# Self-attention: transfers within SBUF in place of permutation matmuls for the stacked query and key parts

## The edit

The placing matmuls, their matrices and their loading are gone. For every pass SyncE issues 56 transfers within SBUF (7 products x 4 heads x keys and queries), each of 16 partitions x 1024 bf16 (32 KB), from `part` to `stacked`, which now has two buffers, used in turn. TensorE still turns the maxima into rows (four 128-column matmuls a head and half), in partitions 96 to 127 of a bank; ScalarE copies the rows of two heads and VectorE those of the other two, 16 partitions each, once after the first maxima and once in the middle. The row of ones is written once by VectorE. The passes are written out on all engines instead of looped.

```diff
-        stacked = st.sb("stacked", [P, 2, HC, S], BF16)
-        place16 = st.sb("place16", [P, HC * 2 * 3, SR], BF16)
+        stacked = st.sb("stacked", [P, 2, 2, HC, S], BF16)
-        nm_row = st.sb("nm_row", [P, ST, HC, SR], BF16)
+        nm_row = st.sb("nm_row", [P, ST, HC, SLOT], BF16)
...
-                sp.dma_start(place, c.dram["part_place"]).then_inc(s["c_in"], 16)
+                def stack(it, which, ready):
+                    for j, parts in enumerate(PART_PRODUCTS):
+                        row = j * DH if j < 6 else SUMS + DH
+                        for hd in range(HC):
+                            sp.dma_start(stacked[row:row + DH, it % 2, which, hd, :],
+                                         part[SLOT * hd:SLOT * hd + DH, parts[which], which, :]).then_inc(ready, 16)
...
+                    sp.wait_ge(s["p3"], it * nU + LH)
+                    stack(it, 1, s["k_in"])
+                    sp.wait_ge(s["p3"], it * nU + nU)
+                    stack(it, 0, s["q_in"])
...
-                pool.wait_ge(s["c_in"], C_IN)
-                pool.tensor_copy(place16[:].rearrange("p a r -> p (a r)"), place)
...
-                    def stack(r):
-                        which = 1 if r < 2 * HC else 0
-                        hd, h = (r // 2, r % 2) if which else (r % HC, (r - 2 * HC) // HC)
-                        if r >= 2:
-                            pe.wait_ge(s["stacked"], it * NR + (r - 1))
-                        out = ps[0:SR, 6 + r % 2, :]
-                        for a in range(3):
-                            last = pe.matmul(out, place16[:, (hd * 2 + which) * 3 + a, :], part[:, a, which, h * 512:(h + 1) * 512],
-                                             start=(a == 0), stop=(a == 2), skip_group_check=True)
-                        if which == 0:
-                            for t in range(4):
-                                last = pe.matmul(out[:, t * P:(t + 1) * P], nm_row[:, 4 * h + t, hd, :], ident16[:],
-                                                 start=False, stop=True, skip_group_check=True)
-                        last.then_inc(s["stack"], 1)
+                    def rows(h, hd):
+                        bank = 6 + hd % 2
+                        if hd >= 2:
+                            pe.wait_ge(s["rows_dve" if hd % 2 else "rows_act"], 2 * (2 * it + h) + 1)
+                        for t in range(4):
+                            last = pe.matmul(ps[SUMS:SUMS + SLOT, bank, t * P:(t + 1) * P], nm_row[:, 4 * h + t, hd, :], ident16[:],
+                                             start=True, stop=True)
+                        last.then_inc(s["rows"], 1)
...
-                        elif m < MH - LATE:
-                            if m == ST:
-                                pe.wait_ge(s["p3"], it * nU + 2)
-                            stack(m - ST)
-                    for r in range(2 * HC - LATE, 2 * HC):
-                        stack(r)
-                    pe.wait_ge(s["p3"], it * nU + 3)
                     pe.wait_ge(s["nm"], it * 2 + 1)
-                    for q in range(HC):
-                        stack(2 * HC + q)
+                    for hd in range(HC):
+                        rows(0, hd)
                     pe.wait_ge(s["v_ready"], it + 1)
...
-                            pe.wait_ge(s["stacked"], it * NR + 3 * HC)
+                            pe.wait_ge(s["rows_act"], 2 * (2 * it) + 2)
+                            pe.wait_ge(s["rows_dve"], 2 * (2 * it) + 2)
+                            pe.wait_ge(s["k_in"], PARTS_IN * (it + 1))
+                            pe.wait_ge(s["q_in"], PARTS_IN * (it + 1))
...
+                    def take(h):
+                        for hd in (0, 2):
+                            act.wait_ge(s["rows"], HC * (2 * it + h) + hd + 1)
+                            act.activation(stacked[SUMS:SUMS + DH, it % 2, 0, hd, h * 512:(h + 1) * 512], ps[SUMS:SUMS + DH, 6, :],
+                                           ACT.Copy).then_inc(s["rows_act"], 1)
...
+                dve.memset(stacked[SUMS:SUMS + DH, :, 1], 1.0)
...
                         last.then_inc(s["nm"], 1)
+                        for hd in (1, 3):
+                            dve.wait_ge(s["rows"], HC * (2 * it + h) + hd + 1)
+                            dve.tensor_copy(stacked[SUMS:SUMS + DH, it % 2, 0, hd, h * 512:(h + 1) * 512],
+                                            ps[SUMS:SUMS + DH, 7, :]).then_inc(s["rows_dve"], 1)
```

More of the change, by code:

```diff
@@ L314 @@
 PART_PRODUCTS = ((0, 0), (1, 0), (2, 0), (0, 1), (1, 1), (0, 2), (1, 2))
-SR = len(PART_PRODUCTS) * DH + 3
 HC = 4
@@ L365, in self_attention @@
         names = ("w_in", "c_in", "x_ready", "init", "proj", "rot", "sum", "v_mm", "v_ready",
-                 "mx_mm", "mx_done", "nm", "p1", "rest", "p2", "p3", "half_mm", "half_done", "qm", "stack", "stacked", "sc", "ex", "dg", "pv", "oT_ready", "o_T", "o_done", "pv_used")
+                 "mx_mm", "mx_done", "nm", "p1", "rest", "p2", "p3", "half_mm", "half_done", "qm", "k_in", "q_in", "rows", "rows_act", "rows_dve", "sc", "ex", "dg", "pv", "oT_ready", "o_T", "o_done", "pv_used")
         s = {n: st.sem(n, primed=n in ("v_mm", "o_done",)) for n in names}
-        C_IN = 32 if rope is not None else 16
         WI = 64 if bv is not None else 48
@@ L371, in self_attention @@
         MH = HC * ST // 2
-        LATE = 3
-        NR = 4 * HC
+        PARTS_IN = 16 * HC * len(PART_PRODUCTS)
+        SUMS = 6 * DH
         LAST = B * NC4 - 1
@@ L376, in self_attention, with passes @@
         EARLY = 0
[L378 to L383, removed]
+        def passes(one):
+            for it in range(B * NC4):
+                one(it, it // NC4, it % NC4, it == LAST)
         def sums_alone(n):
             return causal_after and n < NU2 // LH and n // 2 % ST >= ST // 2
-        place = pt[:].rearrange("p a b n -> p (a b n)")[:, 0:HC * 2 * 3 * SR]
         def slot(hd):
@@ L419, in _ @@
                         sp.dma_start(bv_sb[:], bv[ci]).then_inc(s["w_in"], 16)
-                sp.wait_ge(s["c_in"], C_IN)
+                    sp.wait_ge(s["p3"], it * nU + LH)
+                    stack(it, 1, s["k_in"])
+                    sp.wait_ge(s["p3"], it * nU + nU)
+                    stack(it, 0, s["q_in"])
+                if rope is not None:
+                    sp.wait_ge(s["c_in"], 16)
                 sp.wait_ge(s["w_in"], B * NC4 * WI)
+                sp.wait_ge(s["k_in"], B * NC4 * PARTS_IN)
+                sp.wait_ge(s["q_in"], B * NC4 * PARTS_IN)
             @block.gpsimd
@@ L434, in _ @@
                 pool.tensor_tensor(upper[:], upper[:], c.lower[:], ALU.subtract)
-                pool.drain()
-                pool.wait_ge(s["c_in"], C_IN)
-                pool.tensor_copy(place16[:].rearrange("p a r -> p (a r)"), place)
                 pool.drain()
@@ L549, in scores @@
                         if kt == 0:
-                            pe.wait_ge(s["stacked"], it * NR + ((2 + qh) * HC + 2 * pr + 2))
+                            pe.wait_ge(s["rows_act"], 2 * (2 * it + qh) + pr + 1)
+                            pe.wait_ge(s["rows_dve"], 2 * (2 * it + qh) + pr + 1)
                         if sums_alone(n):
@@ L553, in scores @@
                             for e in range(2):
-                                last = pe.matmul(ps[:, 2 * pr + e, :], stacked[0:SR, 0, 2 * pr + e, t * P:(t + 1) * P],
-                                                 stacked[0:SR, 1, 2 * pr + e, S // 2:S], start=True, stop=True)
+                                last = pe.matmul(ps[:, 2 * pr + e, :], stacked[:, it % 2, 0, 2 * pr + e, t * P:(t + 1) * P],
+                                                 stacked[:, it % 2, 1, 2 * pr + e, S // 2:S], start=True, stop=True)
                             last.then_inc(s["sc"], 1)
@@ L558, in scores @@
                         for e in range(2):
-                            last = pe.matmul(ps[:, 2 * pr + e, :], stacked[0:SR, 1, 2 * pr + e, kt * P:(kt + 1) * P],
-                                             stacked[0:SR, 0, 2 * pr + e, qh * 512:(qh + 1) * 512], start=True, stop=True)
+                            last = pe.matmul(ps[:, 2 * pr + e, :], stacked[:, it % 2, 1, 2 * pr + e, kt * P:(kt + 1) * P],
+                                             stacked[:, it % 2, 0, 2 * pr + e, qh * 512:(qh + 1) * 512], start=True, stop=True)
                         last.then_inc(s["sc"], 1)
@@ L633, in one @@
                             weigh(n)
-                            pe.wait_ge(s["p3"], it * nU + nU)
                             pe.wait_ge(s["nm"], it * 2 + 2)
-                            for q in range(HC):
-                                stack(3 * HC + q)
+                            for hd in range(HC):
+                                rows(1, hd)
                         if n == MH:
@@ L647, in one @@
                     turn(1)
-                passes(pe, one)
+                passes(one)
             @block.scalar
@@ L667, in one @@
```

(24 more changed lines are left out.)

## The computation

```python
q = _apply_rope((x @ w_q.T).reshape(B, S, 16, 16), cos, sin)   # l0a
k = _apply_rope((x @ w_k.T).reshape(B, S, 16, 16), cos, sin)
scores = jnp.einsum('bqhd,bkhd->bhqk', q, k) / math.sqrt(d)
coefs = jax.nn.softmax(scores, axis=-1)
coefs = jnp.where(causal[None, None], coefs, 0.0)
...
dots = jnp.einsum('bhqd,bhkd->bhqk', q, k) * scale              # l3x_s
p = jax.nn.softmax(dots, axis=-1)
h_main = jnp.einsum('bhqk,bhkd->bhqd', p, v)
```

## The kernel as it stood

| | |
|---|---|
| median of 3 runs | 6565.43 us |
| the profiled execution's own time, and its span | 6568.09 us, 6566.1 us |
| share of the span busy: PE, DVE, ACT, POOL | 78%, 56%, 32%, 16% |
| granted TensorE clock, mean of the span | 0.914 |
| stage l0a, 60 to 960 us: busy PE, DVE, ACT, clock | 706.10, 584.15, 401.10 us, 0.93 |
| stage l3x_s, 5070 to 5800 us: busy PE, DVE, ACT, clock | 642.20, 447.83, 378.34 us, 0.98 |
| copies from PSUM to `stacked` (L674), each stage | 128 of 597 ns, 76.4 us |
| maxima (L743), each stage | 128 of 1215 ns; idle before them 1.0 us (l0a), 0.6 us (l3x_s) in all |
| value copy (L772), once a pass | 0.68 us |
| at the start of a stage, POOL before `init`: memset of `nm_row`, cast of `place16` | 3.16 us, 2.48 us |
| l0a, 220 to 228 us (steps 8 to 15 of a pass): PE busy, granted clock | 4.32 of 8 us, 1.00 |
| l0a, 228 to 235 us (right after, placing of the second half): granted clock | 0.76 |

### Profiler output for the unedited kernel

One profiled execution on the slowest core, in us unless ns is written; L12 is line 12 of the kernel. 1 busy time (PEld: TensorE's weight loads), 2 busy tenths in 40 slices (PEclk: granted clock), 3 DMA queues, 4 the chain that ended last, 5 costly groups with the idle time before them and its releaser, 6 DMA issues. The chain is left out here.

```text
span 6566.1 us, 71755 instructions
## 1 busy us (share of the span) xinstructions
PE 5090.8 (78%) x24104; PEld 3020.3 (46%) x24104; DVE 3653.6 (56%) x6113; ACT 2103.5 (32%) x3083; POOL 1022.0 (16%) x762
## 2 busy tenths in 40 slices
PE   6888777856784387678867888878778999887999
PEld 2333332223452233235656677656665333344665
DVE  5766748833336739854555556555563666553112
ACT  3444448910621310032222212222211555531111
POOL 2010100012001124352201111111111111032001
PEclk8999989978987699899989999989988999998999
DMA  1000000031000000000000000000000000001320
GB/s 37 7 4 8 4 7 1 0 121 52 3 9 16 24 18 0 4 8 35 0 11 5 1 5 5 5 5 5 5 12 13 5 5 5 4 9 68 105 90 18
DMA packets 79884, 120.75 MB, mean 18 GB/s; under 512 B 13310, under 2 KB 61770, under 8 KB 78344
## 3 DMA queue, kind: packets, MB, share of 16 engines
q1 hardware_dynamic: 75016, 108.86, 5.0%
q0 software_dynamic: 4608, 8.44, 0.4%
HBM read 101.77 MB, written 19.66 MB: 18 GB/s over the span
## 5 line engine op out<-in xcount | busy, mean ns | idle before, releaser
L1158 PE MATMUL l0x_rho<-l0x_z,l0x_sel 128*77 128x512 f32 x616 | 302.8, 616 | 76.3 <-DVE l0x_z L1122 67.4
L1093 ACT ACTIVATE l0x_h<-l0x_feT,l0x_txb 128x1024 f32 x308 | 329.1, 1138 | 23.5 <-DVE l0x_z L1122 23.3
L693 ACT ACTIVATE l3x_s_pt<-l3x_s_ps 128x1024 f32<-128x1024 f32 x256 | 247.3, 1023 | 102.0 <-PE l3x_s_ps L559 101.9
L2939 PE MATMUL l3a_p_ps<-l3a_wsb,xT 128*128 128x512 f32 x512 | 241.6, 636 | 47.8 <-issue 39.6
L693 ACT ACTIVATE l0a_pt<-l0a_ps 128x1024 f32<-128x1024 f32 x192 | 185.2, 1023 | 168.8 <-PE l0a_ps L559 168.8
L3150 POOL TENSOR_TENSOR l3a_i_Lm<-l3a_i_LT,l3a_masks 128x512 f32<-128x512 f32 x96 | 125.1, 1303 | 723.3 <-PE l3a_i_ps L3072 368.6
L2408 DVE TENSOR_TENSOR_SCAN l2a_r_M<-l2a_r_dl,l2a_r_kv 128x1024 f32<-128x1024 f32 x64 | 213.7, 3339 | 5.8
L1158 PEld LDWEIGHTS l0x_rho<-l0x_z,l0x_sel 128*77 128x77 f32 x616 | 79.7, 149 | 298.2 <-DVE l0x_z L1122 207.8
L1122 DVE SCALAR_TENSOR_TENSOR l0x_z<-l0x_h,l0x_w_col,l0x_z 128x1024 f32<-128x1024 f32 x154 | 197.9, 1285 | 12.2 <-issue 0.9
L762 DVE TENSOR_REDUCE l3x_s_half<-l3x_s_ps 128x1 f32<-128x512 f32 x256 | 164.2, 686 | 60.7 <-PE l3x_s_ps L609 60.0
L762 DVE TENSOR_REDUCE l0a_half<-l0a_ps 128x1 f32<-128x512 f32 x256 | 162.3, 684 | 49.2 <-PE l0a_ps L609 49.2
(11 more groups left out here) (873 smaller groups left out, 11988.8 us busy)
## 6 DMA issues: line engine op xcount, KB each, us to landing
l0f_w<-in_l0f_W SPq DMA_DIRECT2D x16, 512.0 KB, 8.7
l3f_w<-in_l3f_g SPq DMA_DIRECT2D x8, 1024.0 KB, 5.0
l3f_w<-in_l3f_u SPq DMA_DIRECT2D x8, 1024.0 KB, 7.2
l3f_w<-in_l3f_d SPq DMA_DIRECT2D x8, 1024.0 KB, 5.9
l3a_wsb<-in_l3a_w SPq DMA_DIRECT2D x9, 512.0 KB, 3.7
l0a_w<-in_l0a_wqk SPq DMA_DIRECT2D x8, 512.0 KB, 3.3
l0f_e_xr<-rows_in SPq DMA_DIRECT2D x5, 512.0 KB, 4.7
rows_out<-l0f_e_er SPq DMA_DIRECT2D x5, 512.0 KB, 3.2
```

What stands on the lines that cost most here:

```text
L693: act.activation(pt[:, n % 4, :, :], ps[:, 2 * (n % 2):2 * (n % 2) + 2, :], ACT.Exp, scale=DH ** -0.5).then_inc(s["ex"], 1)
L1093: last = act.activation(h[:, t % 2, k, :], feT[:, k, bass.ds(bi * S, S)], ACT.Tanh, bias=txb[:, k, bass.ds(bi * S2 + t, 1)])
L1158: last = pe.matmul(rho[0:S2, hf, :], sel[:, S2 - 1 - t:2 * S2 - 1 - t], z[:, t % 2, hf * 512:(hf + 1) * 512], start=(t == 0), stop=(t == S ...
L2939: last = pe.matmul(ps[:, t % 4, :], c.xT[:, k, t * P:(t + 1) * P], w_sb[:, k, :], start=(k == 0), stop=(k == KC - 1))
```

## Measured

The edit hardly moved the run time (+0.22%).

The changed kernel takes 6580.8 us (median of 9 runs, 6572.95 to 6589.97); the kernel before, run beside it on the same chips, takes 6568.4 us (9 runs, 6559.13 to 6576.25). The ratio is 1.0022 with a 95% interval of 1.0013 to 1.0031: slower by about 12 us. The prediction had 42 us less.

What follows compares the result with a forecast made beforehand. The prediction took VectorE's maxima, then the joins that no engine overlaps, as the path; 46 us from joins plus 10 from stage starts, less 4 for transfers and 10 for the clock, gave 42 us less: 6523 us, range 6492 to 6560.

Steps and rivals of the forecast that it cites:

- The placing matmuls beside the maxima are hidden: In the sixteen maxima of a pass: VectorE never waits for these matmuls, so removing them gains nothing there.
- The first join loses 1.1 us: Between the last cast of the maxima and the first matmul after them: 4.6 us become 3.5 us.
- The second join loses 1.7 us a pass: From cast to exponential: 4.3 us become about 2.6 us, with somewhat more gained in the first stage.
- The start of a stage loses 5 us: At each stage's start a 2.48 us cast and most of a 3.16 us memset leave the path, 10 us in all.
- the forecast 56 us: Gains before losses: 46 us from the joins of 16 passes and 10 us from the two stage starts.
- The transfers fit, and only the first passes lose, 4 us in all: 56 SyncE issues a pass, 25 us plus 3 us landing, fit in 34 us; first passes have 27, losing 2 each.
- The pace of 0.45 us: On SyncE's queue: each transfer was taken to need about 0.45 us to issue, 56 a pass.
- The way to the slower side: On SyncE's queue: a transfer takes 1 us, costing 350 us over 16 passes, 6900 us in all; chance of slower 0.13.
- The clock costs 0.6 us a pass, 10 us in all: TensorE, idler in the maxima, runs matmuls at a lower clock: 0.6 us a pass, 10 us in all.

## Review

### Why the prediction was wrong

The forecast was 6523 us, 42 us faster; the kernel got 12 us slower. The main cause is that SyncE issues the 56 transfers of a pass one after another at 0.65 us each: 36.4 us, and 2 us to the landing of the last, where the second stage has 34.9 us from the first issue to the end of the join's other work, and the first pass of a stage only about 27. With the query transfers issued by ScalarE instead, and nothing else changed, the kernel took 6542.6 us, 38 us less. The second cause, nearly as large, is TensorE's clock: with TensorE also given unused matmuls in the maxima and the join, the kernel took 6504.7 us, another 38 us less. A join is here the stretch between maxima and the scores that need them, in which the engines wait for one another; each pass has two. Point by point:

- The placing matmuls beside the maxima are hidden, so taking them out gives nothing there: right for that stretch, 18.2 us before and 18.3 us after. They did something else, though: they kept TensorE working.
- The first join loses 1.1 us: right once the two losses are out of the way. It went from 6.4 us to 5.2 us in the kernel with two issuers and a filled join, and to 6.0 us with two issuers alone, the row matmuls running at half the clock. In the changed kernel it is 8.7 us.
- The second join loses 1.7 us a pass: right in the second stage, 33.2 to 31.5 us for the part of the pass that holds it, in every kernel with the change. In the first stage, where somewhat more was forecast, that part fell by 1.7 us in the mean too (50.1 to 48.4), by 0.1 to 2.9 in single passes.
- The start of a stage loses 5 us: right. From the first transpose of the norm to the first maximum it took 46.4 us in the first stage and 51.8 before, 33.0 us in the second and 38.0 before; in the other kernels with the change the gain was 3.6 to 5.0 us.
- Together that is the forecast 56 us, and it was really there: in the kernel with both losses out of the way the two stages took 1487.4 us, 58.3 us less than the 1545.7 before.
- The transfers fit, and only the first passes lose, 4 us in all: this is the step that failed first, by the size of one term, the pace. (The forecast's own numbers, 28 us against 27, give 1 us and not 2 for a first pass, which changes nothing.) The pace of 0.45 us was read from the issue of a 1 KB load; a transfer between partitions of SBUF measured 0.59 us for the issue and 0.65 from one to the next. At 0.45 the 56 take 25 us and leave room, at 0.65 they take 36 and leave none. TensorE waited 17.5 us in the first stage and 40.4 in the second, 11 us of each in the first pass; part of these waits it would have had anyway, for the copies of the rows and the values. The whole loss was some 36 us (1556.8 us for the two stages, 1521.0 with two issuers), about half of it in the two first passes, whose joins took 15.2 and 15.6 us and 6.0 with two issuers, the rest nearly all in the later passes of the second stage, 2.6 us each. The way to the slower side was named in the prediction, with a pace of 1 us and 350 us of loss; the truth lay between the two paces, and a break-even, the window of 34 us less the 3 us of landing, by 56, which is 0.55 us, would have shown how thin the margin was.
- The clock costs 0.6 us a pass, 10 us in all: the mechanism was right and the term mis-sized, 34 us for 10. From two issuers alone to both stretches filled the stages went from 1521.0 to 1487.4 us, 34 us or 2.1 us a pass. I had priced the row matmuls in the join only, and not the scores behind it, where TensorE sets the pace: the 16 steps took 25.1 us and not 23.7.

The sum as measured, by the two stages: 58.3 us gained (56 forecast), 35.8 us lost to the issues (4 forecast), 33.6 us to the clock (10 forecast), which leaves 11.1 us lost. The three are differences along one chain of kernels, from the kernel before to the changed one, so they must add up to the direct difference, and their sum proves nothing; each comes from one profiled execution a kernel and is good to a few us. What each shows is its own comparison. That bytes set the pace is ruled out by the kernel with half the bytes in each transfer (one run, 6575.2 us, 36.41 us for the 56 issues); that something behind the queues does, by the two issuers, which kept 0.65 and 0.68 us each while both issued. That the written-out passes cost something is ruled out by the kernel before with its loop alone written out (ratio 0.9995, 0.9985 to 1.0005).

The Trainium skill has both causes. The Trainium skill's page "DMA: Bandwidth & Descriptors", section "Issuing engines are not separate DMA queues", says that starting transfers from several engines saves only the sequencer's time, "which is usually small relative to the DMA itself". The rule agrees with these runs and the remark does not: that time was nearly the whole cost of the transfers here, since 0.65 us an issue, 56 times, stood against 2.0 us of landing, and sharing it between two engines gave 38 us. The Trainium skill's page "TensorE: Matmul & The Clock Gate", section "HAM oscillation — how this bites in real kernels", describes a loop in which a wait for a transfer lets the clock fall and each round starts slow. The trace agrees: the granted clock was 0.50 in the joins that waited for a transfer, at 5175 and 5593 us, and 0.62 in the first 6.4 us of scores behind the last one. But here a join without any such wait was enough: with two issuers it was 0.55 in the join and 0.51 in the 5 us behind it.

What stays open: whether fewer and larger transfers would keep 0.65 us each, since none that covers four heads was tried; why a transfer within SBUF holds the queue longer than a load from memory; and whether the unused matmuls in the join would do without those in the maxima, or with one issuer.

### What to carry to other kernels

Before work moves from an engine to many small transfers, count the issues: number times the pace of one issuer, plus one landing, against the window; take the pace from an issue of the same kind, and work out the pace at which it no longer fits. Work that is hidden on TensorE may still pay for the clock of what follows: where it goes, look at TensorE's share of busy time up to and through the next join, and price the stretch behind the join at the lower clock. What surrounds a change can decide its sign: here two issuers and then the unused matmuls gave 38 us each, and turned 12 us lost into 64 us gained.

### What the runs showed that I had not expected

- The issue of a transfer within SBUF held its queue for 0.59 us (median; 0.51 to 1.6), on SyncE and ScalarE alike (0.61 there), with 16 or 32 KB; the loads of 1 KB and 64 KB from memory held it 0.43 us in the same stage, with more packets each (144 and not 32).
- Two engines issuing at once kept each its own pace (0.590 and 0.611 us for an issue).
- TensorE working 0.60 of every 1.13 us in the last eight maxima, and little in the join, brought the clock down in the join; with the maxima filled and the join left light (1.61 of 5.00 us) it fell later, within the join, and was still low in the first scores (0.74 and 0.77 in 5 us), where it costs more: the 16 steps kept 25.0 us.
